# Two sequences stacked on the partitions for the rotary embedding: two 64-row products in two PSUM banks, on a constants' part that ACT writes first

## The chip, the core and the metric

The kernel runs on one core of one Trainium2 chip. A core has five engines that run their own instruction streams and wait for each other by semaphores: PE (TensorE, matmuls, whose results go to the eight PSUM banks), ACT (ScalarE), DVE (VectorE), POOL (GpSimd) and SP (SyncE, which here only issues DMA transfers). The metric is the device time of one execution in microseconds.

## What is computed

The input is 16 sequences of 256 tokens with 128 features, in float32. The output is x + attn(xn) + ffn(xn), with xn the layer norm of x. The attention part is a gated unit with a local quadratic and a global linear branch; the lines that matter here:

```
x = _ln(x, ln1_w, ln1_b)
qk = _silu(x @ Wqk.T + bqk)                                   # 32 features
v = _silu(x @ Wv.T + bv)                                      # 256 features
heads = qk[..., None, :] * gamma + beta                       # four heads of 32
quad_q, lin_q, quad_k, lin_k = map(_rope, (heads 0 to 3))     # rotary embedding
quad_att = einsum(qq, qkk) / 64 + bias                        # in groups of 64 tokens
quad_out = einsum(relu(quad_att) ** 2, v)
lin_kv = einsum(lk, v) / n;  lin_out = einsum(lq, lin_kv)
out = _silu(x @ Wg.T + bg) * (quad_out + lin_out)
out = _ln(out @ Wo.T + bo, ln2_w, ln2_b)
```

The feed-forward part mixes each token with the one before it, and gives sigmoid(xr Wr) * (relu(xk Wk)^2 Wv). The rotary embedding turns pairs of features by an angle that depends on the position: x1 cos - x2 sin and x2 cos + x1 sin.

## The kernel before

The work is cut into eight units of 512 tokens, that is two sequences (NB = 2, SEQ = 256), with tokens or features on the 128 partitions. All buffers are placed by hand, every wait is written out, and each engine has one program: a prologue, then a loop over the units `for u in range(units)`, in which the early stages of unit u + 1 are worked between the late stages of unit u. What stands in a program's text is the order of the engine; there is no scheduler. When unit 0's input is normalized, split in a high and a low part (xhi, xlo) and projected, the loop begins.

The rotary embedding as it stands: the weights Wqk are projected twice, once with the two halves of the features swapped, so that one matmul gives qk on partitions 0 to 31 and the swapped qk on 32 to 63 (project_qk, lines 911 to 917). ACT's silu (L690) writes both to s, 64 partitions by 512 columns. Z holds s times the table of cosines and signed sines on partitions 0 to 63 (POOL's L333, for unit 0 DVE's L605), and the bare table on partitions 64 to 127, loaded once by SP (L247). One matmul of Z with a 128x128 matrix of gammas and betas then gives all four rotated heads for the 512 columns (rotary_heads, L934), because beta's part only needs the table. The result, p_heads, fills PSUM bank 2. ACT copies it out: kl (L704, both keys), qb (L707, queries), lqs (L711), after which one DMA moves the quadratic keys to kb and another the linear queries. The constants for gamma and beta are built by POOL at the start (L383).

PE's loop has the order scores (L962), transposes of the linear keys (linear_keys, L969), transposes of the next unit's input (L902), keys of the feed-forward part (L977), receptance (L987), the next unit's qk projection (L906 to L909), keys by values (L997), quadratic (L1005) and linear (L1014) attention, the next unit's rotary product (L934) and gate projection, the feed-forward values (L1024), the output projection (L1035), and the next unit's value projection (L944 to L946). The last unit leaves out the next unit's parts.

ACT's loop: silu of the values (L741), relu of the scores (L746), the next unit's xhi (L684), squares of the scores (L757), relu of the keys (L763), the receptance's tanh (L769), silu of the next qk (L690), the evacuation of keys by values (kvs, L776), the next but one input's normalization (L676), the bias written to the output's bank (L798), the heads' copies, silu of the gate (L723), and the bias written into the banks of the values (L732), on which L944 waits.

The PSUM banks before: 0 and 1 attention and values; 2 the transposed keys, keys by values, and p_heads; 3 and 4 gate; 5 receptance and feed-forward; 6 the output; 7 the scores and qk.

Of the kernel before, what the change touches and what calls it, by code (L numbers as in the profile page):

```python
# [12 lines left out]
P = 128  # L13
SEQ = 256
# [18 lines left out]
W_QK, W_V, W_G, W_O, W_R, W_K, W_F = 0, 64, 320, 576, 832, 960, 1088  # L33
W_ALL = 1216

V_LN1W, V_LN1B, V_MUR, V_MUK, V_BG, V_BQK, V_HEADS = 0, 1, 2, 3, 4, 6, 7
V_ALL = 11
# [8 lines left out]
def block_kernel(nc, x, weights, vectors, rows, consts, out):  # L46
# [8 lines left out]
    with ExitStack() as ctx:  # L55
# [14 lines left out]
        heads = sb("heads", [P, 4 * QK])  # L70
        mhalf = sb("mhalf", [P, 2, NT])
# [43 lines left out]
        s = sb("s", [2 * QK, UNIT])  # L115
        Z = sb("Z", [P, NB, SEQ])
# [35 lines left out]
        p_column, p_row = ps[:, 7, 0:EC + 1], ps[:, 2, E:2 * E]  # L152
        p_last = [p_o, p_k]

# [4 lines left out]
        row_loaded, w_rest_loaded, rope_loaded = sem("row_loaded"), sem("w_rest_loaded"), sem("rope_loaded")  # L159
# [56 lines left out]
        def _(sp):  # L216
# [22 lines left out]
            def store(n):  # L239
# [6 lines left out]
            lower = consts[2 * QK:P, C_ROPE:C_ROPE + SEQ]  # L246
            sp.dma_start(Z[2 * QK:P, :, :], lower.unsqueeze(1).to_broadcast([P - 2 * QK, NB, SEQ])  # L247
                         ).then_inc(rope_loaded, 16)
# [28 lines left out]
        def _(pool):  # L277
# [104 lines left out]
            for h in range(4):  # L382
                pool.tensor_scalar(heads[:, h * QK:(h + 1) * QK], cst[:, C_HEADEYE:C_HEADEYE + QK],  # L383
                                   vec[:, V_HEADS + h:V_HEADS + h + 1], None, ALU.mult
                                   ).then_inc(heads_built, 1)
# [36 lines left out]
        def _(dve):  # L422
# [161 lines left out]
            def output_means():  # L584
# [18 lines left out]
            dve.wait_ge(s_ready, 1)  # L603
            dve.wait_ge(cst_loaded, 16)
            dve.tensor_tensor(Z[0:2 * QK, :, :], s[:].rearrange("p (b n) -> p b n", b=NB),  # L605
                              rope[0:2 * QK, :].unsqueeze(1).to_broadcast([2 * QK, NB, SEQ]),
                              ALU.mult).then_inc(Z_ready, 1)
# [63 lines left out]
        def _(act):  # L671
# [14 lines left out]
            def silu_qk(n):  # L686
                act.wait_ge(qk_done, n + 1)
                if n:
                    act.wait_ge(Z_ready, n)
                act.activation(s[:], p_qk[0:2 * QK, :], ACT.Silu, bias=pbias[0:2 * QK, EC:EC + 1]  # L690
                               ).then_inc(s_ready, 1)

            def first_heads():
                act.wait_ge(heads_done, 1)
                act.activation(kb[QK:2 * QK, :], p_heads[2 * QK:3 * QK, :], ACT.Identity).then_inc(k_copied, 16)
                act.activation(qb[0:2 * QK, :], p_heads[0:2 * QK, :], ACT.Identity).then_inc(heads_ready, 1)
                act.activation(kl[2 * QK:P, :], p_heads[2 * QK:P, :], ACT.Identity).then_inc(heads_ready, 1)
                act.activation(lqs[0:QK, :], p_heads[0:QK, :], ACT.Identity).then_inc(heads_ready, 1)

            def move_heads(n):  # L700
# [3 lines left out]
                act.activation(kl[2 * QK:P, :], p_heads[2 * QK:P, :], ACT.Identity).then_inc(heads_ready, 1)  # L704
                act.wait_ge(lq_ready, n)
                act.wait_ge(scores_done, n)
                act.activation(qb[0:2 * QK, :], p_heads[0:2 * QK, :], ACT.Identity).then_inc(heads_ready, 1)  # L707
# [3 lines left out]
                act.activation(lqs[0:QK, :], p_heads[0:QK, :], ACT.Identity).then_inc(heads_ready, 1)  # L711
# [115 lines left out]
            for u in range(units):  # L827
# [11 lines left out]
                high_kv(u)  # L839
                if u == 0:  # L840
                    centre_output()
# [21 lines left out]
        def _(pe):  # L863
# [3 lines left out]
            def warm_up():  # L867

                pe.wait_ge(idle_ready, 1)
                for i in range(WARM):  # L870
                    pe.matmul(ps[:, (0, 1, 6)[i % 3], :], idle[:],  # L871
# [33 lines left out]
            def project(n, dst, at):  # L905
                pe.matmul(dst, whi[:, at:at + P], xhi[:], start=True, stop=False)  # L906
                pe.matmul(dst, wlo[:, at:at + P], xhi[:], start=False, stop=False)  # L907
                pe.wait_ge(xlo_ready, n + 1)
                return pe.matmul(dst, whi[:, at:at + P], xlo[:], start=False, stop=True)  # L909

            def project_qk(n):
# [5 lines left out]
                project(n, p_qk, W_QK).then_inc(qk_done, 1)  # L917

            def project_gate(n):
                if n:  # L920
                    pe.wait_ge(xnT_ready, n + 1)
                    pe.wait_ge(kr_ready, n)
                for c in range(EC):
                    project(n, p_g[:, c, :], W_G + c * P).then_inc(g_done, 1)

            def rotary_heads(n):
                if n:
                    pe.wait_ge(kv_ready, NB * n)
                else:
                    pe.wait_ge(heads_built, 4)  # L930
                    pe.wait_ge(rope_loaded, 16)
                    pe.wait_ge(row_ready, 1)
                pe.wait_ge(Z_ready, n + 1)
                pe.matmul(p_heads, heads[:], Z[:].rearrange("p b n -> p (b n)"), start=True, stop=True  # L934
# [192 lines left out]
```

## Time and profile before

| | us |
|---|---|
| Median of 3 runs | 128.41 (128.25 to 128.83) |
| The profiled execution, its own time | 129.74 |
| Its span, first to last instruction | 127.1 |
| PE busy | 119.8 (94% of the span) |
| ACT busy | 94.5 (74%) |
| DVE busy | 90.7 (71%) |
| POOL busy | 83.4 (66%) |

The profile shows one execution. Busy time alone doesn't tell what sets the end; the chain of waits does: it is followed back from the last instruction, at each step to what released that instruction, or to the one before it on its engine. Matmuls overlap in the records, so the time that a group of them holds the engine is read from where the next group begins. A matmul in float32 is two instructions in the records; the projections and the linear attention run in float32r and are one each.

### The profile page before, as it was taken

The numbers are of one execution on the slowest core, as the hardware profiler recorded it, in microseconds if no ns is written. First come the engines' busy times: TensorE is split into PE (matmuls) and PEld (weight loads), VectorE is DVE, ScalarE is ACT, GpSimd is POOL, SyncE is SP. The second block draws the span as 40 slices with busy tenths as digits, with TensorE's granted clock in tenths as the row PEclk, the third lists the DMA queues.
The fourth block names the chain that finished last, engine by engine and source line by source line (L and its number), as shares of the span: only waits on it lengthen the run. The fifth ranks groups of instructions, "written<-read, shape, count | busy, mean of one in ns | idle before, by whom it ended". The sixth has DMA issues, their size and how long they took to land.

```text
span 127.1 us, 3007 instructions
## 1 busy us (share of the span) xinstructions
PE 119.8 (94%) x963; PEld 94.7 (75%) x963; DVE 90.7 (71%) x301; ACT 94.5 (74%) x194; POOL 83.4 (66%) x101
## 2 busy tenths in 40 slices
PE   6979999999999999999999999999999999999950
PEld 2445777788689978797679868997779767986940
DVE  0677997799757974887667875797485666478573
ACT  1638798996889788877889598978887783877240
POOL 5456349964995499476976499449948736665061
PEclk9999999999999999999999999999999999999996
DMA  4964320024021602033202502030204011100202
GB/s 113 286 128 160 95 103 8 0 71 139 5 85 30 166 11 88 14 95 101 60 27 53 154 8 83 21 103 0 83 10 104 19 41 41 46 0 0 85 0 85
DMA packets 12545, 8.64 MB, mean 68 GB/s; under 512 B 2193, under 2 KB 10898, under 8 KB 12530
## 3 DMA queue, kind: packets, MB, share of 16 engines
q1 hardware_dynamic: 10672, 6.80, 18.3%
q10 hardware_dynamic: 1858, 1.66, 5.2%
q8 instruction: 7, 0.11, 0.4%
q14 instruction: 8, 0.07, 0.2%
HBM read 5.36 MB, written 2.11 MB: 59 GB/s over the span
## 4 chain that ended last, share of the span: by engine, by line
PE 82%; ACT 10%; issue 4%; DVE 2%; ACTq 0%; POOL 0%; DVEq 0%; POOLq 0%
PE ps L1005 11%; PE ps L1035 9%; PE ps L997 6%; PE ps L977 6%; PE ps L987 6%; PE ps L934 5%; PE ps L871 4%; PE ps L902 4%; PE ps L909 4%; PE ps L1024 4%; PE ps L906 3%; PE ps L962 3%; PE ps L907 3%; PE ps L944 3%; PE ps L1014 3%
## 5 line engine op out<-in xcount | busy, mean ns | idle before, releaser
L344 POOL TENSOR_TENSOR lqs<-qb,lqs 32x512 fp32r<-32x512 f32 x8 | 10.3, 1293 | 13.4 <-ACT lqs L711 10.5
L1005 PEld LDWEIGHTS ps<-a,v 128*128 128x128 f32 x128 | 14.9, 191 | 3.3 <-issue 3.3
L1005 PE MATMUL ps<-a,v 128*128 128x128 f32 x128 | 16.4, 281 | 0.0
L1035 PE MATMUL ps<-wo,gated 128*128 128x128 f32 x128 | 15.7, 276 | 0.1
L1035 PEld LDWEIGHTS ps<-wo,gated 128*128 128x128 f32 x128 | 14.9, 192 | 0.3 <-issue 0.3
L374 POOL TENSOR_TENSOR rstd<-var,mhalf 128x4 f32<-128x4 f32 x7 | 7.1, 1018 | 10.6 <-DVE var L548 10.6
L527 DVE TENSOR_TENSOR gated<-ps,g 128x512 f32<-128x512 f32 x14 | 9.0, 686 | 7.1 <-PE ps L1014 7.1
L367 POOL TENSOR_TENSOR rest<-ffn,xb 128x512 f32<-128x512 f32 x8 | 10.2, 1280 | 5.4 <-DVE ffn L535 4.8
L906 PE MATMUL ps<-xhi,whi 128*128 128x512 f32 x24 | 12.9, 538 | 0.7 <-issue 0.7
L741 ACT ACTIVATE v<-ps 128x512 f32<-128x512 f32 x16 | 9.4, 594 | 5.1 <-PE ps L946 4.4
L296 POOL TENSOR_TENSOR rstd<-var,mhalf 128x8 f32<-128x8 f32 x7 | 11.6, 1655 | 1.8 <-DVE var L442 1.5
L723 ACT ACTIVATE g<-ps,pbias 128x512 f32<-128x512 f32 x16 | 10.8, 676 | 0.9 <-issue 0.5
L516 DVE SCALAR_TENSOR_TENSOR kvs<-ps,kvs 32x256 fp32r<-32x256 f32 x16 | 6.7, 419 | 6.7 <-ACT kvs L776 6.5
L987 PEld LDWEIGHTS ps<-w,xr 128*128 128x128 f32 x64 | 8.4, 191 | 3.8 <-issue 3.7
L554 DVE SCALAR_TENSOR_TENSOR Y<-o,rstd,rest 128x128 f32<-128x128 f32 x32 | 10.7, 395 | 0.0
L333 POOL TENSOR_TENSOR Z<-s,cst 64x512 f32<-64x512 f32 x7 | 8.8, 1263 | 2.4 <-ACT s L690 2.4
L353 POOL TENSOR_TENSOR xb<-X,row 128x512 f32<-128x512 f32 x8 | 10.2, 1273 | 0.0
L944 PE MATMUL ps<-whi,xhi 128*128 128x256 f32 x32 | 9.7, 302 | 0.2 <-ACT ps L732 0.2
L676 ACT ACTIVATE xa<-X,shift,rstd 128x128 f32<-128x128 f32 x24 | 9.8, 483 | 0.0
L909 PE MATMUL ps<-xlo,whi 128*128 128x512 f32 x24 | 9.6, 399 | 0.0
L326 POOL TENSOR_TENSOR step<-xnT 128x512 f32<-128x512 f32 x8 | 8.3, 1032 | 2.0 <-DVE xnT L469 2.0
L907 PE MATMUL ps<-xhi,wlo 128*128 128x512 f32 x24 | 9.4, 392 | 0.0
(108 smaller groups left out, 314.7 us busy)
## 6 DMA issues: line engine op xcount, KB each, us to landing
X<-in_x SPq DMA_DIRECT2D x7, 256.0 KB, 4.5
Q<-ratio_rows SPq DMA_DIRECT2D x7, 256.0 KB, 3.4
out_y<-Y SPq DMA_DIRECT2D x7, 256.0 KB, 2.2
lqs<-lqs ACTq DMA_DIRECT2D x8, 64.0 KB, 2.0
ratio_rows<-qT SPq DMA_DIRECT2D x28, 0.5 KB
kb<-kl ACTq DMA_DIRECT2D x7, 64.0 KB, 2.0
w<-in_weights SPq DMA_DIRECT2D x1, 320.0 KB, 9.8
w<-in_weights SPq DMA_DIRECT2D x1, 288.0 KB, 3.4
```

What stands on the lines that cost most here:

```text
L296: pool.tensor_tensor(rstd[n % 2][:], var[n % 2][:], mhalf[:], ALU.pow).then_inc(rstd_ready, 1)
L344: pool.tensor_tensor(lqs[QK:2 * QK, :], qb[0:QK, :], lqs[0:QK, :].bitcast(F32), ALU.subtract).then_inc(lq_ready, 1)
L353: pool.tensor_tensor(xb[:], X[u % NX][:], ln2b.unsqueeze(1).to_broadcast([P, NT, D]), ALU.add).then_inc(xb_ready, 1)
L554: dve.scalar_tensor_tensor(out=Y[u % 2][:, t, :], in0=o1[:, t, :], scalar=rstd3[:, t:t + 1], in1=rest[:, t * D:(t + 1) * D], op0=ALU.mult, ...
L723: act.activation(g[n % 2][:, c, :], p_g[:, c, :], ACT.Silu, bias=pbias[:, c:c + 1]).then_inc(g_ready, 1)
L906: pe.matmul(dst, whi[:, at:at + P], xhi[:], start=True, stop=False)
L907: pe.matmul(dst, wlo[:, at:at + P], xhi[:], start=False, stop=False)
L909: return pe.matmul(dst, whi[:, at:at + P], xlo[:], start=False, stop=True)
L944: pe.matmul(dst, xhi[:, at], whi[:, wv], start=False, stop=False, skip_group_check=True)
L987: last = pe.matmul(p_r[:, tile(t)], xr[:].rearrange("p b n -> p (b n)")[:, tile(t)], w[:, W_R:W_R + D], start=True, stop=True)
L1005: pe.matmul(p_att[:, c, tile(t)], v[:, t, c * P:(c + 1) * P], a2[:, t, :], start=(t == 0), stop=False, skip_group_check=True)
L1035: last = pe.matmul(bank[:, tile(t)], gated[:, c, tile(t)], wo[:, c, :], start=False, stop=(c == EC - 1), skip_group_check=True)
```

## The change

Two sequences now lie one above the other on the partitions. The weights of qk and swapped qk stand twice side by side, so that the projection gives the same 64 rows on partitions 0 to 63 and 64 to 127. ACT's silu takes the first sequence's columns from the lower half and the second's from the upper half, in two instructions of 64x256, so s and Z are 128 partitions by 256 columns, and Z is one product of 128x256. The rotary product becomes two matmuls of 64 rows, one for each sequence, which write 256 columns in banks 6 and 7. Beta's part no longer goes through Z: it is the same for every unit, so PE computes it once in the prologue (rotated_offsets), DVE copies it to SBUF (offsets), and from unit 1 on ACT writes it into the two banks before the product, which adds to it (head_offsets, start=False). For unit 0 the product adds to what rotated_offsets left in PSUM. SP's load of Z's lower half goes away, the weights have 64 more columns, and POOL builds betas and heads with two products in place of four.

The banks are dealt out anew: p_heads in 6 and 7, the output in bank 2, and the transposed keys, keys by values, receptance and feed-forward products all in bank 5. That brings other waits: the transposes of the keys wait for the last unit's feed-forward result, receptance for DVE's copy of the keys, keys by values for the tanh, and the scores of unit 0 for all four copies of its heads, since bank 7 holds one of them.

```diff
         p_att = p_v = ps[:, 0:2, :]
-        p_lk = p_kv = p_heads = ps[:, 2, :]
+        p_heads = ps[:, 6:8, 0:SEQ]
-        p_r = p_ffn = ps[:, 5, :]
-        p_o = ps[:, 6, :]
+        p_lk = p_r = p_kv = p_ffn = ps[:, 5, :]
+        p_o = ps[:, 2, :]
         p_scores = p_qk = ps[:, 7, :]
...
-            sp.dma_start(Z[2 * QK:P, :, :], lower.unsqueeze(1).to_broadcast([P - 2 * QK, NB, SEQ])
-                         ).then_inc(rope_loaded, 16)
...
             def rotary_inputs(n):
-                pool.wait_ge(s_ready, n + 1)
+                pool.wait_ge(s_ready, NB * (n + 1))
                 if n:
                     pool.wait_ge(heads_done, n)
-                pool.tensor_tensor(Z[0:2 * QK, :, :], s[:].rearrange("p (b n) -> p b n", b=NB),
-                                   rope[0:2 * QK, :].unsqueeze(1).to_broadcast([2 * QK, NB, SEQ]),
-                                   ALU.mult).then_inc(Z_ready, 1)
+                pool.tensor_tensor(Z[:], s[:], rope, ALU.mult).then_inc(Z_ready, 1)
...
-            dve.wait_ge(s_ready, 1)
+            dve.wait_ge(offsets_done, 1)
+            dve.tensor_copy(offsets[:], p_heads[:, 0, :]).then_inc(offsets_ready, 1)
+            dve.wait_ge(s_ready, NB)
             dve.wait_ge(cst_loaded, 16)
...
+            dve.tensor_tensor(Z[:], s[:], rope, ALU.mult).then_inc(Z_ready, 1)
...
-                act.activation(s[:], p_qk[0:2 * QK, :], ACT.Silu, bias=pbias[0:2 * QK, EC:EC + 1]
-                               ).then_inc(s_ready, 1)
+                for b in range(NB):
+                    at = slice(b * 2 * QK, (b + 1) * 2 * QK)
+                    act.activation(s[at, :], p_qk[at, b * SEQ:(b + 1) * SEQ], ACT.Silu,
+                                   bias=pbias[at, EC:EC + 1]).then_inc(s_ready, 1)
+
+            def head_offsets(n):
...
+                act.wait_ge(s_ready, NB * (n + 1))
+                act.wait_ge(offsets_ready, 1)
+                act.activation(p_heads, offsets[:].unsqueeze(1).to_broadcast([P, NB, SEQ]), ACT.Identity
+                               ).then_inc(seeds_ready, 1)
...
                 high_kv(u)
+                if u + 1 < units:
+                    head_offsets(u + 1)
...
+            def rotated_offsets():
+                pe.wait_ge(betas_built, 1)
+                pe.wait_ge(s_ready, NB)
+                for b in range(NB):
+                    at = slice(b * 2 * QK, (b + 1) * 2 * QK)
+                    last = pe.matmul(p_heads[:, b, :], betas[at, :], rope[at, :], start=True, stop=True)
+                last.then_inc(offsets_done, 1)
+
             def rotary_heads(n):
-                if n:
-                    pe.wait_ge(kv_ready, NB * n)
+
+                if n:
+                    pe.wait_ge(seeds_ready, n)
                 else:
...
                 pe.wait_ge(Z_ready, n + 1)
-                pe.matmul(p_heads, heads[:], Z[:].rearrange("p b n -> p (b n)"), start=True, stop=True
-                          ).then_inc(heads_done, 1)
+                for b in range(NB):
+                    at = slice(b * 2 * QK, (b + 1) * 2 * QK)
+                    last = pe.matmul(p_heads[:, b, :], heads[at, :], Z[at, :], start=False, stop=True,
+                                     skip_group_check=True)
+                last.then_inc(heads_done, 1)
...
-                    pe.wait_ge(heads_ready, 1)
-                else:
-                    pe.wait_ge(heads_ready, 3 * u + 2)
+                pe.wait_ge(heads_ready, 3 * (u + 1))
...
             def linear_keys(u):
-                pe.wait_ge(heads_ready, 3 * (u + 1))
+                if u:
+                    pe.wait_ge(ffn_ready, u)
+                else:
+                    pe.wait_ge(xnT_ready, 1)
...
             def receptance(u):
-                if u:
-                    pe.wait_ge(ffn_ready, u)
-                else:
-                    pe.wait_ge(xnT_ready, 1)
+                pe.wait_ge(lk_ready, u + 1)
...
                 pe.wait_ge(v_ready, 2 * (u + 1))
-                pe.wait_ge(lk_ready, u + 1)
+                pe.wait_ge(rt_ready, u + 1)
...
             project_gate(0)
+            rotated_offsets()
             rotary_heads(0)
```

Three places in the order of the instructions show it. On PE, in the prologue behind the gate's projection (names: xn is the normalized input, cst the table of constants), before:

```order
L909 MATMUL ps<-xlo,whi 128x512 [waits xlo_ready]
L934 MATMUL ps<-Z,heads 128x512 [waits row_ready,Z_ready,rope_loaded,heads_built]
L894 MATMUL ps<-cst,xn 128x128 [waits xn_ready,xlo_ready]
L894 MATMUL ps<-cst,xn 128x128 [waits xn_ready] x3
L944 MATMUL ps<-whi,xhi 128x256 [waits vbias_ready]
L945 MATMUL ps<-wlo,xhi 128x256
```
After, two products of betas with the table stand ahead of the rotary product, which has become two and waits for DVE's copy of the first:

```order
L932 MATMUL ps<-xlo,whi 128x512 [waits xlo_ready]
L959 MATMUL ps<-cst,betas 128x256 [waits s_ready,betas_built]
L959 MATMUL ps<-cst,betas 128x256
L972 MATMUL ps<-Z,heads 128x256 [waits Z_ready,offsets_ready,heads_built]
L972 MATMUL ps<-Z,heads 128x256
L917 MATMUL ps<-cst,xn 128x128 [waits xn_ready,xlo_ready]
L917 MATMUL ps<-cst,xn 128x128 [waits xn_ready] x3
```
PE's stream got two instructions longer here, and the wait for offsets_ready goes through DVE and back. Every PE instruction behind them comes after that.

On PE, in unit 0, from the receptance (w, xr) to the keys by values (lk, v), before:

```order
L987 MATMUL ps<-w,xr 128x128 [waits mix_ready,xnT_ready]
L987 MATMUL ps<-w,xr 128x128 x3
L906 MATMUL ps<-xhi,whi 128x512 [waits a1_ready,xhi_ready]
L907 MATMUL ps<-xhi,wlo 128x512
L909 MATMUL ps<-xlo,whi 128x512 [waits xlo_ready]
L997 MATMUL ps<-v,lk 32x256 [waits lk_ready,v_ready]
L997 MATMUL ps<-v,lk 32x256 x7
```
and after:

```order
L1024 MATMUL ps<-w,xr 128x128 [waits mix_ready,lk_ready]
L1024 MATMUL ps<-w,xr 128x128 x3
L929 MATMUL ps<-xhi,whi 128x512 [waits a1_ready,xhi_ready]
L930 MATMUL ps<-xhi,wlo 128x512
L932 MATMUL ps<-xlo,whi 128x512 [waits xlo_ready]
L1034 MATMUL ps<-v,lk 32x256 [waits rt_ready,v_ready]
L1034 MATMUL ps<-v,lk 32x256 x7
```
Nothing has moved, but receptance now waits for lk_ready (DVE's copy) and the keys by values for rt_ready (ACT's tanh). The later units have the same with ffn_ready gone from receptance.

On ACT, in unit 1, from the qk silu (s) to the first copy of the heads (kl), before:

```order
L690 ACTIVATE s<-ps,pbias 64x512 [waits Z_ready,qk_done]
L776 ACTIVATE kvs<-ps 64x256 [waits att_done,kv_done]
L776 ACTIVATE kvs<-ps 64x256
L676 ACTIVATE xa<-X,shift,rstd 128x128 [waits xaT_done,shift_ready]
L676 ACTIVATE xa<-X,shift,rstd 128x128 x3
L798 ACTIVATE ps<-bo 128x512 [waits o1_ready,wo_ready]
L704 ACTIVATE kl<-ps 64x512 [waits k_copied,lk_done,heads_done]
```
and after:

```order
L696 ACTIVATE s<-ps,pbias 64x256 [waits Z_ready,qk_done]
L696 ACTIVATE s<-ps,pbias 64x256
L797 ACTIVATE kvs<-ps 64x256 [waits att_done,kv_done]
L797 ACTIVATE kvs<-ps 64x256
L704 ACTIVATE ps<-offsets 128x2x256 [waits offsets_ready,s_ready]
L680 ACTIVATE xa<-X,shift,rstd 128x128 [waits xaT_done,shift_ready]
L680 ACTIVATE xa<-X,shift,rstd 128x128 x3
L819 ACTIVATE ps<-bo 128x512 [waits o1_ready,wo_ready]
L722 ACTIVATE kl<-ps 64x512 [waits k_copied,lk_done,heads_done]
```
The silu is two instructions, and the copy of the offsets into PSUM stands between the evacuation kvs and the normalization xa.

## Rows read from the trace of the kernel before

**Rows 1.** Page, part 1: busy time, share of the span and instructions of each engine.
```profile
PE 119.8 (94%) x963; PEld 94.7 (75%) x963; DVE 90.7 (71%) x301; ACT 94.5 (74%) x194; POOL 83.4 (66%) x101
```

**Rows 2.** Chain of waits by time, unit 3: start us, us, what.
```profile
57.46 0.62 PE ps L962 x16
...
61.47 1.00 PE ps L997 x16
...
62.47 1.98 PE ps L1005 x16
...
64.94 0.86 PE ps L934 x2
...
68.07 1.79 PE ps L1035 x16
...
71.27 0.61 PE ps L962 x16
```

**Rows 3.** Timeline, unit 3: start, us, engine, line, operation, count [idle before <-releaser].
```profile
58.67 0.28 DVE L510 COPY lk<-ps 128x128 f32<-128x128 f32 x1
...
59.72 1.05 PE L987 MATMUL ps<-w,xr 128*128 128x128 f32 x8
...
60.91 0.60 ACT L769 ACTIVATE rt<-ps 128x512 f32<-128x512 f32 x1
...
61.40 1.07 PE L997 MATMUL ps<-v,lk 128*32 128x256 f32 x16
...
62.54 0.78 ACT L776 ACTIVATE kvs<-ps 64x256 fp32r<-64x256 f32 x2 [0.33 <-PE ps L997]
...
64.77 0.58 ACT L798 ACTIVATE ps<-bo 128x512 f32<-128x512 f32 x1
...
65.83 0.59 ACT L704 ACTIVATE kl<-ps 64x512 f32<-64x512 f32 x1 [0.48 <-PE ps L934]
...
68.83 1.11 ACT L732 ACTIVATE ps<-row 128x512 f32<-128x512 f32 x2
...
69.61 0.36 PE L944 MATMUL ps<-whi,xhi 128*128 128x256 f32 x1
```

**Rows 4.** Timeline, the head of the program.
```profile
10.68 0.68 ACT L690 ACTIVATE s<-ps,pbias 64x512 f32<-64x512 f32 x1 [0.36 <-PE ps L909]
...
11.40 0.68 DVE L605 TENSOR_TENSOR Z<-s,cst 64x512 f32<-64x512 f32 x1 [0.81 <-ACT s L690]
...
12.23 1.10 PE L934 MATMUL ps<-Z,heads 128*128 128x512 f32 x2 [0.25 <-DVE Z L605]
...
15.12 0.69 PE L962 MATMUL ps<-qb,kb 128*64 128x64 f32 x16
...
15.28 0.59 ACT L698 ACTIVATE lqs<-ps 32x512 fp32r<-32x512 f32 x1
...
15.92 0.43 PE L969 MATMUL ps<-cst,kl 32*128 32x32 f32 x4
```

**Rows 5.** Timeline, the end of unit 0.
```profile
20.64 0.78 ACT L776 ACTIVATE kvs<-ps 64x256 fp32r<-64x256 f32 x2 [0.35 <-PE ps L997]
...
24.55 0.59 ACT L704 ACTIVATE kl<-ps 64x512 f32<-64x512 f32 x1
...
28.14 0.19 PEld L944 LDWEIGHTS ps<-whi,xhi 128*128 128x128 f32 x1 [0.37 <-ACT ps L732]
```

**Rows 6.** Timeline, the end of unit 6 and the last unit.
```profile
106.21 1.02 PE L934 MATMUL ps<-Z,heads 128*128 128x512 f32 x2
...
107.27 0.60 ACT L704 ACTIVATE kl<-ps 64x512 f32<-64x512 f32 x1 [2.02 <-PE ps L934]
...
115.88 1.07 PE L997 MATMUL ps<-v,lk 128*32 128x256 f32 x16
...
115.98 0.60 ACT L769 ACTIVATE rt<-ps 128x512 f32<-128x512 f32 x1 [0.29 <-PE ps L987]
```

**Rows 7.** Groups by line and shape: busy us, mean ns | idle before.
```profile
L648 DVE TENSOR_TENSOR gated<-ps,g 128x256 f32<-128x256 f32 x4 | 1.4, 418 | 1.2 <-PE ps L1014 1.2
```

More of the change, by code:

```diff
@@ L30 @@
 EPS = 1e-5
[L33 to L37, printed above, removed]
+W_QK, W_V, W_G, W_O, W_R, W_K, W_F = 0, 128, 384, 640, 896, 1024, 1152
+W_ALL = 1280
+V_LN1W, V_LN1B, V_MUR, V_MUK, V_BG, V_BQK, V_HEADS, V_BETAS = 0, 1, 2, 3, 4, 6, 7, 11
+V_ALL = 15
 R_BV, R_BO, R_LN2W, R_LN2B = 0, 256, 384, 512
@@ L381, in _ @@
             pool.wait_ge(vec_loaded, 16)
[L382 to L385, printed above, removed]
+            eye = cst[:, C_HEADEYE:C_HEADEYE + QK].unsqueeze(1).to_broadcast([P, 4, QK])
+            for tile, at, built in ((betas, V_BETAS, betas_built), (heads, V_HEADS, heads_built)):
+                pool.tensor_tensor(tile[:].rearrange("p (h j) -> p h j", h=4), eye,
+                                   vec[:, at:at + 4].unsqueeze(2).to_broadcast([P, 4, QK]), ALU.mult
+                                   ).then_inc(built, 1)
             rstds(1)
@@ L703, in move_heads @@
                 act.wait_ge(k_copied, 16 * n)
-                act.activation(kl[2 * QK:P, :], p_heads[2 * QK:P, :], ACT.Identity).then_inc(heads_ready, 1)
+                act.activation(by_sequence(kl[2 * QK:P, :]), p_heads[2 * QK:P, :, :],
+                               ACT.Identity).then_inc(heads_ready, 1)
                 act.wait_ge(lq_ready, n)
                 act.wait_ge(scores_done, n)
-                act.activation(qb[0:2 * QK, :], p_heads[0:2 * QK, :], ACT.Identity).then_inc(heads_ready, 1)
+                act.activation(by_sequence(qb[0:2 * QK, :]), p_heads[0:2 * QK, :, :],
+                               ACT.Identity).then_inc(heads_ready, 1)
                 act.wait_ge(heads_ready, 3 * n + 1)
@@ L710, in move_heads @@
                 act.wait_ge(att_done, EC * n)
-                act.activation(lqs[0:QK, :], p_heads[0:QK, :], ACT.Identity).then_inc(heads_ready, 1)
+                act.activation(by_sequence(lqs[0:QK, :]), p_heads[0:QK, :, :],
+                               ACT.Identity).then_inc(heads_ready, 1)
             def copy_queries(n):
@@ L870, in warm_up @@
                 for i in range(WARM):
-                    pe.matmul(ps[:, (0, 1, 6)[i % 3], :], idle[:],
+                    pe.matmul(ps[:, i % 3, :], idle[:],
                               idle[:].unsqueeze(1).to_broadcast([P, NT, P]), start=True, stop=True)
@@ L903, in transposes, with project @@
                 last.then_inc(xaT_done, 1)
-            def project(n, dst, at):
-                pe.matmul(dst, whi[:, at:at + P], xhi[:], start=True, stop=False)
-                pe.matmul(dst, wlo[:, at:at + P], xhi[:], start=False, stop=False)
+            def project(n, dst, high, low):
+                pe.matmul(dst, high, xhi[:], start=True, stop=False)
+                pe.matmul(dst, low, xhi[:], start=False, stop=False)
                 pe.wait_ge(xlo_ready, n + 1)
-                return pe.matmul(dst, whi[:, at:at + P], xlo[:], start=False, stop=True)
+                return pe.matmul(dst, high, xlo[:], start=False, stop=True)
             def project_qk(n):
@@ L1108 @@
     bqk, gamma, beta = np.asarray(L0_attn_bqk), np.asarray(L0_attn_gamma), np.asarray(L0_attn_beta)
-    vectors[0:2 * QK, V_BQK] = np.concatenate([bqk, bqk[swap]])
-    heads = np.concatenate([gamma.T, gamma.T[swap], beta.T, beta.T[swap]])
-    vectors[:, V_HEADS:V_HEADS + 4] = heads[:, [1, 0, 2, 3]]
+    order = [1, 0, 2, 3]
+    for b in range(NB):
+        at = slice(b * 2 * QK, (b + 1) * 2 * QK)
+        vectors[at, V_BQK] = np.concatenate([bqk, bqk[swap]])
+        vectors[at, V_HEADS:V_HEADS + 4] = np.concatenate([gamma.T, gamma.T[swap]])[:, order]
+        vectors[at, V_BETAS:V_BETAS + 4] = np.concatenate([beta.T, beta.T[swap]])[:, order]
     away = np.minimum(np.abs(np.arange(P) - (GROUP - 1)), MAX_REL)
```

45 lines of the change are left out of this document (27 added, 18 removed).

## Prediction

> **What bounds the kernel now.** I read the page's busy times first: PE is busy 94% of the span [rows 1]. Then the chain of waits in order of time [rows 2]: from one unit's scores (L962, 57.46 us) to the next unit's (71.27 us) the chain is PE group behind PE group, 13.81 us a unit, and so it is in units 1 to 5. There only a shorter PE stream, or a wait put into it, changes the time. The timeline then shows the places where another engine stands in the chain: the head, where PE waits for DVE and ACT [rows 4]; the end of unit 0, where ACT works without a gap and PE waits for its bias copies [rows 5]; the end of unit 6, where ACT waits for the rotary product and PE then for ACT; and the last unit, where PE has less work between a product and its evacuation [rows 6]. The change touches all of them. The sum is made on the profiled execution of 129.74 us (span 127.1); the median of the runs shown is 128.41, and I add the difference to that.
>
> **The rotary product itself.** Before, its two instructions of 512 columns take 0.86 us [rows 2], or 0.215 us per 256 columns. After, there are four instructions of 256 columns, two for each 64-row tile. The trace has no two row tiles in flight together, so the streaming lies between 0.86 us (one after another) and 2 x 0.215 = 0.43 us (side by side). The nearest row is L997, four 32-column tiles: its sixteen instructions of 256 columns would need 16 x 0.215 = 3.44 us one by one and hold the chain for 1.00 us. That is 4 x 0.215 = 0.86 us, full overlap, and 0.14 us for the switch into tiles. The switch out shows behind it: the sixteen instructions of L1005 take 1.98 us, the same sixteen shapes of L1035, with no tiles ahead, 1.79; so 0.19 us. I take full overlap: 0.43 + 0.14 + 0.19 = 0.76 us, 0.10 less than before. The other end is 1.19, or 0.33 more. The Trainium skill ("TensorE: Matmul & The Clock Gate", Part 3: Packing small matmuls) says that four row tiles of 32 rows ran 3.07 times as fast as one by one; no run here shows row tiles, and by that the side-by-side value holds. "TensorEngine Tiling (Array Packing)", Key Properties, in the same skill says that a change of tiling mode drains the engine, which speaks against splitting one short product; the 0.33 us above agree with it and eat most of the 0.43 us.
>
> **Bank 5 now carries one thing after another.** The transposed keys, the receptance, the keys-by-values and the feed-forward products share it, so two waits move into PE's stream. Receptance waits for DVE's copy L510, over at 58.67 + 0.28 = 58.95 us, and starts at 59.72 [rows 3]: nothing, with 0.77 us of cover. Keys-by-values (L997) waits for ACT's tanh (L769): 60.91 + 0.60 = 61.51 us, and 0.04 us from ACT to PE, as between L698's end at 15.87 and L969 at 15.92 [rows 4]. L997 starts at 61.40, so it comes **0.15 us later in every unit**, and what is queued behind it on PE with it.
>
> **ACT.** The silu becomes two of 64x256. Two such, the kvs pair, take 0.78 us [rows 3] against 0.68 of the one [rows 4]; with the bias operand I allow 0.2 us more. It lies in the 0.33 us that ACT waits before kvs; without that cover kvs would move by 0.2. The new copy of the constants' part is a 128x512 write into PSUM like L798, 0.58 us [rows 3]; of the pair L732, 1.11 us for two, the second adds 0.52, and 0.52 is what I take. It goes between kvs and L798, and ACT idles 0.48 us ahead of kl (L704), so that cover is just used up. Unit by unit: kvs at 62.54 + 0.15; L798 at 64.77 + 0.15 + 0.52 = 65.44; kl, 0.52 to 0.62 later, at about 66.00, which is 0.17 after its old 65.83. The chain kl to L732 has no slack, so the first bias copy ends at 68.83 + 0.17 + 0.59 = 69.59, and PE may start L944 at 69.63. PE itself arrives at 69.61 + 0.15 - 0.10 = 69.66. So a unit costs **0.05 us more**, and if ACT loses another 0.1 it costs that too; a shorter rotary product gains nothing here, because ACT is level with PE. Units 1 to 5: 5 x 0.05 = 0.25 us, bounds -0.3 and +0.75.
>
> POOL's product for Z has half the columns; the rotary product follows back to back in the chain [rows 2] and doesn't wait for Z now, so this is worth nothing. The removed load of Z's lower half, the two multiplications for four that build the constants, and the 64 columns more of weights lie under the warm-up: nothing, either way by less than 0.1 us.
>
> **The head.** Before [rows 4]: silu 10.68, Z (L605) from 11.40 to 12.08, rotary 12.23 to 13.33, four copies on ACT until 15.28 + 0.59 = 15.87, L969 at 15.92; the scores L962 ran under these copies, at 15.12. After: the two silus end at about 11.6. PE's idle time ahead of the product begins at 12.23 - 0.25 = 11.98, with the tail of the gate's last projection before it, so I let the constants' product start at 11.9, its second halves at 12.12. An instruction of 512 columns is done 1.02 - 0.43 = 0.59 us after its start [rows 6], one of 256 columns 0.215 earlier, 0.38; so this one is done at 12.50. DVE copies 128x256 (0.42, as L648 [rows 7]) and only then multiplies Z (0.42, started at most 0.07 early), ready at 13.35. The rotary pair starts at 13.40 and is done at 13.40 + 0.22 + 0.38 = 14.00: **0.67 us** later than 13.33. The copies end that much later. And the scores now wait for all four copies, since bank 7 holds half of the product: their 0.62 us [rows 2] stand between the last copy and L969 instead of under it. L969 comes 0.67 + 0.62 = **1.29 us** later. If the tiles run one by one, both products add 0.43 more.
>
> **Unit 0's end.** ACT has no gap from kvs at 20.64 to kl at 24.55 and on to the bias copies that PE waits for 0.37 us at 28.14 [rows 5]. The new copy lies in that stretch: **0.52 us**, with 0.05 for the tanh, 0.57.
>
> **Unit 6's end.** ACT waits 2.02 us for the rotary product and starts kl at 107.27 [rows 6]; the copy is hidden there. The product starts at 106.21 + 0.15 + 0.14 = 106.50 and its second halves 0.215 later, done after 0.38 at 107.10, against 107.23: **-0.1 us**.
>
> **The last unit** has no projection between receptance and L997. Its tanh starts at 115.98, when the receptance is done, and ends at 116.58; L997 starts at 115.88 now and at 116.62 then [rows 6]: **0.74 us**, all on the chain.
>
> **Sum:** 1.29 + 0.57 + 0.25 - 0.1 + 0.74 = 2.75 us. The profiled execution would take 132.5 us, the median 128.41 + 2.75, rounded 131.1 us.
>
> **The rivals.** (1) The row tiles run one after another. The head costs 0.86 more, units 1 to 5 cost 0.15 + 0.33 = 0.48 each (2.4 for 0.25), unit 6 gives +0.3: 2.75 + 0.86 + 2.15 + 0.4 = 6.2 us, 134.6. For it: no row shows row tiles. Against: column tiles overlap fully. (2) Half overlap: the second instruction of a tile must start before the other tile's first, so three steps of 0.215 us instead of two. Head 0.43 more, middle units 0.15 + 0.12 = 0.27 each, unit 6 0.2 more: 2.75 + 0.43 + 1.1 + 0.2 = 4.5 us, 132.9. The skill's Part 3 named above says that matmuls start and end in program order, which would do this; L997's four tiles in 0.86 us speak against it here. (3) **Faster than before:** ACT is not level with PE after all, and the switches vanish behind the waits of neighbours. Then a unit could gain up to 0.43 us, seven times 3.0, against 2.6 for head, unit 0 and tail: 128.0 us. It decides from a gain of 0.37 us a unit; but kl would have to start 0.2 us before ACT is free of L798, and the tanh wait alone takes 0.15. (4) The head is cheaper than I think, because ACT's stretch in unit 0 takes up part of the delay: 1 us less in all, 130.1; with a small gain per unit as well, within 0.5% of 128.41, which is about what a measurement of this kernel can tell from no change. (5) The change doesn't do what it says, because the rotary product then waits for the copy of the constants: the copy starts some 0.7 us after kvs, at 63.4, and is done near 64.0, while PE reaches the product at 64.94 [rows 2] or later; so no.
>
> **How the numbers follow.** Forecast, 129.9 to 132.0 us: 0.63. Half overlap 0.14, one by one 0.14, cheap middle or head within 0.5%: 0.05, faster 0.03, and 0.01 for the rest. The range runs from 129.8 to 133.2: it takes in half overlap and leaves out rival 1 and the small or negative ones, about 0.2. Faster by over 0.5% 0.03, within 0.05, slower 0.92.
>
> **What would show it.** In the profile after: the unit period of units 1 to 5 between 13.8 and 13.95 us; PE waiting for ACT's tanh before keys-by-values, 0.1 to 0.2 us in each unit and 0.7 in the last; no idle time of ACT ahead of the kl copy; the four rotary instructions in two pairs, 0.43 us of streaming; the first keys' transposes (L969) near 17.2 us instead of 15.92; unit 1's value projection (L944, 28.14 us) near 30.0. I am wrong if the pairs don't overlap (period above 14.2 us), if the tanh wait is hidden, or if the head's delay doesn't reach unit 1.

## The result and the profile after

| | before | after |
|---|---|---|
| Median of the runs, us | 128.62 (128.25 to 128.85) | 135.37 (133.76 to 136.59) |
| Ratio to before, 95% interval | | 1.0425 [1.0361, 1.0488] |
| The profiled execution, us | 129.74 | 134.34 |
| Its span | 127.1 | 132.3 |

The forecast was 131.1 us, the range 129.8 to 133.2: slower, as forecast, but by 4.2% and not by 2%. (Two of the four runs after were slower at a lower granted clock, 0.98 where the others had 0.99; the ratio leaves them out, the median doesn't.) The two profiled executions differ by 4.60 us, where the sum had 2.75.

Page, part 1, against [rows 1]:
```profile
PE 120.1 (91%) x983; PEld 95.6 (72%) x983; DVE 90.7 (69%) x302; ACT 101.2 (76%) x209; POOL 79.2 (60%) x99
```
PE has 0.3 us more to do and its share falls from 94% to 91%: PE doesn't work longer, it waits. ACT has 6.7 us more.

Chain of waits, unit 3, against [rows 2] (start us, us, what):
```profile
60.45 0.61 PE ps L999 x16
...
63.90 0.60 ACT rt L790
64.64 1.07 PE ps L1034 x16
...
68.17 0.63 PE ps L972 x4
68.80 0.43 PE ps L929
69.23 0.23 PE ps L930
...
74.60 0.62 PE ps L999 x16
```
From scores to scores it is 14.15 us instead of 13.81, so in all of units 1 to 5, and ACT's tanh (L790) now stands in the chain ahead of keys-by-values (L1034). The rotary product, four instructions, holds the chain for 0.63 us instead of 0.86. The timeline, first whole and then cut to 68.6 to 68.7 us, shows how they lie:
```profile
68.10 0.70 PE L972 MATMUL ps<-Z,heads 64*128 64x256 f32 x4
...
68.42 0.38 PE L972 MATMUL ps<-Z,heads 64*128 64x256 f32 x2
```
They start two by two, so the two row tiles do run side by side; but the pairs are 0.32 us apart, and not the 0.215 of one instruction's streaming.

Timeline of unit 3, against [rows 3]:
```profile
62.71 1.05 PE L1024 MATMUL ps<-w,xr 128*128 128x128 f32 x8
...
63.90 0.59 ACT L790 ACTIVATE rt<-ps 128x512 f32<-128x512 f32 x1
...
64.64 1.07 PE L1034 MATMUL ps<-v,lk 128*32 128x256 f32 x16 [0.18 <-ACT rt L790]
...
65.77 0.78 ACT L797 ACTIVATE kvs<-ps 64x256 fp32r<-64x256 f32 x2 [0.28 <-PE ps L1034]
...
66.58 0.60 ACT L704 ACTIVATE ps<-offsets 128x512 f32<-128x512 f32 x1
67.11 1.64 ACT L680 ACTIVATE xa<-X,shift,rstd 128x128 f32<-128x128 f32 x4
...
68.66 0.58 ACT L819 ACTIVATE ps<-bo 128x512 f32<-128x512 f32 x1
...
69.26 0.59 ACT L722 ACTIVATE kl<-ps 64x512 f32<-64x512 f32 x1
...
72.27 1.11 ACT L753 ACTIVATE ps<-row 128x512 f32<-128x512 f32 x2
...
72.92 0.39 PE L983 MATMUL ps<-whi,xhi 128*128 128x256 f32 x1
```
The tanh ends at 63.90 + 0.59 = 64.49, and L1034 starts 0.15 us later, not 0.04. From kvs to L819 ACT takes 68.66 - 65.77 = 2.89 us, before 64.77 - 62.54 = 2.23; there is no idle time left ahead of kl. And the first bias copy ends at 72.86, just ahead of the value projection L983 at 72.92, which therefore waits for it.

Timeline of the head, against [rows 4]:
```profile
10.51 0.97 ACT L696 ACTIVATE s<-ps,pbias 64x256 f32<-64x256 f32 x2 [0.37 <-PE ps L932]
...
11.74 0.70 PE L959 MATMUL ps<-cst,betas 64*128 64x256 f32 x4
...
12.49 0.42 DVE L608 COPY offsets<-ps 128x256 f32<-128x256 f32 x1 [2.08 <-PE ps L959]
...
12.83 0.41 DVE L611 TENSOR_TENSOR Z<-s,cst 128x256 f32<-128x256 f32 x1
...
13.39 0.70 PE L972 MATMUL ps<-Z,heads 64*128 64x256 f32 x4 [0.95 <-DVE Z L611]
...
14.19 0.59 ACT L709 ACTIVATE kb<-ps 32x512 f32<-32x512 f32 x1 [1.43 <-PE ps L972]
...
16.05 0.59 ACT L715 ACTIVATE lqs<-ps 32x512 fp32r<-32x512 f32 x1
...
16.89 0.69 PE L999 MATMUL ps<-qb,kb 128*64 128x64 f32 x16 [0.79 <-ACT lqs L715]
...
17.51 0.43 PE L1009 MATMUL ps<-cst,kl 32*128 32x32 f32 x4
```
Product, DVE's copy, Z and rotary product follow each other as forecast. That the rotary product starts at 13.39 for 13.40 is in part luck: this execution reached the silu at 10.51, the one before at 10.68. The four copies come behind it, and the scores 0.25 us behind the last copy's end at 16.64. Counted from the silu, the first transposes come after 17.51 - 10.51 = 7.00 us instead of 15.92 - 10.68 = 5.24, so the head costs 1.76 us.

The end of unit 0, against [rows 5], and unit 6 with the last unit, against [rows 6], in the timeline:
```profile
30.44 0.39 PE L983 MATMUL ps<-whi,xhi 128*128 128x256 f32 x1 [0.85 <-ACT ps L753]
...
111.30 0.59 ACT L722 ACTIVATE kl<-ps 64x512 f32<-64x512 f32 x1 [1.15 <-PE ps L972]
...
116.87 0.69 PE L999 MATMUL ps<-qb,kb 128*64 128x64 f32 x16
...
119.90 0.60 ACT L790 ACTIVATE rt<-ps 128x512 f32<-128x512 f32 x1 [0.29 <-PE ps L1024]
...
120.64 1.07 PE L1034 MATMUL ps<-v,lk 128*32 128x256 f32 x16 [0.78 <-ACT rt L790]
```
In the kernel before, PE's own row at the end of unit 0 was this; the 0.37 us of [rows 5] are the weight load's:
```profile
28.14 0.39 PE L944 MATMUL ps<-whi,xhi 128*128 128x256 f32 x1 [0.18 <-ACT ps L732]
```
So PE's wait for the bias copies there goes from 0.18 to 0.85 us, and the whole tanh stands in the last unit's chain.

By the starts of the first keys' transposes (L969, now L1009), of the scores of each unit, and of the last keys-by-values:

| place | forecast, us | the two traces |
|---|---|---|
| head, to the first transposes | +1.29 | 17.51 - 15.92 = +1.59 |
| unit 0's end, to unit 1's scores | +0.57 | 32.05 - 29.76 - 1.59 = +0.70 |
| units 1 to 5 | +0.25 | 70.78 - 69.07 = +1.71 |
| unit 6 | -0.1 | 14.04 - 14.13 = -0.09 |
| last unit, scores to keys-by-values | +0.74 | 3.77 - 2.92 = +0.85 |
| sum | +2.75 | +4.76 |

The last output stores are issued at 129.22 instead of 124.46 us, again +4.76. Of the 2.01 us that were missing, 1.46 are in the five middle units, 0.34 us each where 0.05 was forecast.

### The profile page after: what moved, and what is told of

Same layout as the page of the kernel before. It is cut to its first block, busy times and chain, and to the rows that moved or that the text cites. A ratio compares the mean times of both kernels' runs of the same rounds, so it can differ in the third digit from the quotient of the medians.

```text
span 132.3 us, 3067 instructions
## 1 busy us (share of the span) xinstructions
PE 120.1 (91%) x983; PEld 95.6 (72%) x983; DVE 90.7 (69%) x302; ACT 101.2 (76%) x209; POOL 79.2 (60%) x99
## 4 chain that ended last, share of the span: by engine, by line
PE 67%; ACT 18%; issue 7%; DMA 3%; DVE 2%; ACTq 0%; DVEq 0%
PE ps L1042 10%; PE ps L1072 10%; PE ps L1034 6%; ACT a L778 4%; PE ps L1061 4%; PE ps L999 4%; PE ps L929 4%; ACT rt L790 4%; PE ps L925 4%; DMA vec<-in_vectors 3%; PE ps L972 3%; PE ps L983 3%; PE ps L932 3%; PE ps L930 3%; PE ps L1051 3%
## 5 line engine op out<-in xcount | busy, mean ns | idle before, releaser
L929 PE MATMUL ps<-xhi,whi 128*128 128x512 f32 x24 | 10.8, 452 | 0.7 <-issue 0.7
L1024 PEld LDWEIGHTS ps<-w,xr 128*128 128x128 f32 x64 | 8.4, 191 | 3.8 <-issue 2.4
L983 PE MATMUL ps<-whi,xhi 128*128 128x256 f32 x32 | 9.8, 307 | 0.9 <-ACT ps L753 0.9
L1034 PE MATMUL ps<-v,lk 128*32 128x256 f32 x128 | 8.6, 383 | 2.0 <-ACT rt L790 2.0
```

What stands on the lines that cost most here:

```text
L929: pe.matmul(dst, high, xhi[:], start=True, stop=False)
L983: pe.matmul(dst, xhi[:, at], whi[:, wv], start=False, stop=False, skip_group_check=True)
L1034: last = pe.matmul(p_kv[r * QK:(r + 1) * QK, 0:E], lk[:, 2 * b + t, :], v[:, 2 * b + t, :], start=(t == 0), stop=(t == 1))
```

## The experiments

The account to be tested (A where an expectation uses letters): a middle unit loses about 0.25 us to the wait for the tanh and 0.1 to ACT, whose bias copies are as late as PE; the row tiles gain nothing; the head loses to the constants' product with its copy and to the scores' wait. The rivals put the same time on one other cause each. The heads differ from one profile to the next even where their programs are the same (first scores at 16.59 us in experiment 3, 16.89 in the changed kernel, 18.84 in experiment 6), so each experiment is read from its unit periods (scores to scores) beside its ratio to the kernel before, run on the same chip.

**1. The tanh wait alone, in the kernel before.**
```diff
                 pe.wait_ge(lk_ready, u + 1)
+                pe.wait_ge(rt_ready, u + 1)
```


> The kernel before, in which the keys by values also wait for the tanh (ACT L769), as they do after the change; nothing else differs. Theory A (after its trace: the tanh ends 0.15 us after PE could have begun, and the switch into 32-column tiles, 0.10 us, only starts when the wait is over): 0.1 us in unit 0, 0.25 us in each of units 1 to 6, 0.78 us in the last, together +2.4 us. Theory B (the switch goes on while PE waits, the hand-over is 0.04 us; as predicted): 0.15 us a unit and 0.74 in the last, +1.7 us. Theory C (the middle units became longer through the row tiles and banks, not the wait): only the last unit, +0.8 us.

Ratio 1.0176 [1.0100, 1.0252], period 14.08 us in units 1 to 6 (+0.27). From scores to keys-by-values it is 4.26 us for 4.01, and 3.77 for 2.92 in the last unit, both exactly as in the changed kernel. Timeline, unit 3:
```profile
61.27 0.59 ACT L769 ACTIVATE rt<-ps 128x512 f32<-128x512 f32 x1
...
62.01 1.07 PE L998 MATMUL ps<-v,lk 128*32 128x256 f32 x16 [0.18 <-ACT rt L769]
```
Again 0.15 us from the tanh's end to PE. One wait, without anything else of the change, costs 0.25 us a unit, 0.85 in the last, and so more than all that was forecast for the middle. The ratio alone, 1.3 to 3.2 us, could not tell theory A (2.4) from theory B (1.7); the periods do. Unit 0 took 15.16 us for 14.65, 0.51 more where 0.1 was expected; 0.33 of that is a wait of PE for DVE (xk, ahead of L977) that the kernel before doesn't show there.

**2. The scores' wait alone, in the kernel before.** Unit 0 only.
```diff
-                    pe.wait_ge(heads_ready, 1)
+                    pe.wait_ge(heads_ready, 3)
```


> The kernel before, in which the scores of unit 0 wait for all copies of the heads (heads_ready 3 for 1), as after the change. Theory A (the delay of the head goes through to the end): the scores' 0.62 us move onto the chain, with 0.2 us from the last copy to the first product, +0.8 us. Theory B (ACT's gapless stretch at the end of unit 0 takes up a delay of PE): between 0 and +0.3 us.

Ratio 1.0061 [1.0009, 1.0113], which is 0.8 us, with 0.1 to 1.5 in its interval; all later periods 13.81. Timeline of the head:
```profile
9.93 0.69 ACT L690 ACTIVATE s<-ps,pbias 64x512 f32<-64x512 f32 x1 [0.37 <-PE ps L909]
...
14.52 0.59 ACT L698 ACTIVATE lqs<-ps 32x512 fp32r<-32x512 f32 x1
...
15.36 0.69 PE L962 MATMUL ps<-qb,kb 128*64 128x64 f32 x16 [0.93 <-ACT lqs L698]
```
The scores start 0.25 us after the copy's end here too, so that is the price of this wait and not of the new product. The 0.62 us of the scores plus 0.21 more than the assumed 0.04 is 0.83. From the silu to L969 it takes 15.98 - 9.93 = 6.05 us instead of 5.24, so 0.81. From L969 to unit 1's scores it then takes 0.19 us less than in the kernel before (13.65 for 13.84), so 0.62 us are left there: nearer to theory A (0.8) than to B (0 to 0.3).

**3. Keys-by-values in a bank of its own** (bank 4, with the feed-forward keys), so that it doesn't wait for the tanh; the last output bank moves to bank 3.
```diff
-        p_lk = p_r = p_kv = p_ffn = ps[:, 5, :]
+        p_lk = p_r = p_ffn = ps[:, 5, :]
-        p_k = ps[:, 4, :]
+        p_k = p_kv = ps[:, 4, :]
...
-                pe.wait_ge(rt_ready, u + 1)
+                pe.wait_ge(lk_ready, u + 1)
+                pe.wait_ge(kr_ready, u + 1)
```


> The changed kernel with keys by values in bank 4, beside the feed-forward keys, so that they wait for the relu of those (done 0.5 us earlier) and not for the tanh; the last unit's second output half moves to bank 3 for that. Theory A (the tanh wait is most of what the middle units lost): period 13.90 us for 14.15, last unit 0.78 shorter, 2.3 us less than the changed kernel. Theory C (row tiles, banks and ACT's copy made the middle longer): 0.8 us less, from the last unit alone, period 14.1 or more.

Ratio 1.0145 [1.0069, 1.0221]. Periods 13.91 (-0.24), unit 0 14.93 (-0.23), keys-by-values 4.01 and 2.92 us behind the scores as before the change. Over the program, by the periods, that is 0.23 + 5 x 0.24 + 0.25 + 0.85 = 2.5 us of the 4.8. Timeline, unit 3:
```profile
63.37 1.07 PE L1035 MATMUL ps<-v,lk 128*32 128x256 f32 x16
...
71.00 1.11 ACT L753 ACTIVATE ps<-row 128x512 f32<-128x512 f32 x2
...
71.65 0.39 PE L983 MATMUL ps<-whi,xhi 128*128 128x256 f32 x1
```
No idle time stands ahead of L1035 any more. The first bias copy ends at 71.59 and L983 starts at 71.65: ACT still sets the last 0.10 us over 13.81.

**4. No copy of the constants' part on ACT**; the product starts anew, so that from unit 1 on beta's part is missing in the heads. In place of the copy the product waits for the silu and the last unit's copies of the heads.
```diff
-                    head_offsets(u + 1)
...
-                    last = pe.matmul(p_heads[:, b, :], heads[at, :], Z[at, :], start=False, stop=True,
+                    last = pe.matmul(p_heads[:, b, :], heads[at, :], Z[at, :], start=(n > 0), stop=True,
```


> The changed kernel without ACT's copy of the constants' part into PSUM (head_offsets): from unit 1 on the rotary product starts anew, so beta's part is left out of the heads there. Theory A (the copy costs only where ACT has no gap): 0.09 us in each of units 1 to 5, 0.55 us in unit 0, 1.0 us less than the changed kernel. Theory D (the copy, through the bias copies that PE waits for, sets the longer period): 0.3 us a unit and 0.6 us in unit 0, 2.1 us less.

Ratio 1.0332 [1.0244, 1.0420]. Unit 0 14.66 (-0.50), middle periods 14.04 (-0.12). The copy costs 0.50 us in unit 0, where 0.52 was forecast, and a tenth in the others, where the tanh wait is the larger part. Together with experiment 3 nothing of the middle units is left over: 0.34 = 0.24 + 0.10.

**5. The constants' part earlier in the prologue**: its first half and DVE's copy ahead of the projections, the second half where it was.
```diff
             transposes(0)
+            rotated_offsets(0)
...
-            rotated_offsets()
+            rotated_offsets(1)
```


> The changed kernel in which the constants' part is computed and copied to SBUF for the first sequence ahead of the qk projection, where PE waits 0.73 us anyway, and only the second sequence's part stays behind the gate's projection. So unit 0's product waits for Z alone, and not for PE, DVE and PE again. Theory A (this round trip is the head's first delay and goes through to the end): the product is done about 1.0 us earlier, 0.9 us less than the changed kernel. Theory B (a delay of the head is taken up at the end of unit 0): 0 to 0.3 us less.

Ratio 1.0337 [1.0256, 1.0418]; the first scores come at 15.94 instead of 16.89, all periods stay. Timeline of the head:
```profile
10.06 0.41 DVE L607 COPY offsets<-ps 128x256 f32<-128x256 f32 x1
...
12.36 0.78 PE L972 MATMUL ps<-Z,heads 64*128 64x256 f32 x4
...
13.24 0.59 ACT L709 ACTIVATE kb<-ps 32x512 f32<-32x512 f32 x1 [0.19 <-PE ps L972]
```
The copies start at 13.24 for 14.19, 0.95 us earlier by the clock of the profile. Counted from the silu, which this execution reached at 10.79, they start 2.45 us behind it instead of 3.68. So the constants' round through DVE costs about 1.2 us of the head, and what is left there, 16.55 - 10.79 = 5.76 us to the first transposes for 5.24 before the change, is less than the scores' wait of experiment 2.

**6. The switch into column tiles ahead of the wait**: a 32-column product, whose result nobody reads, is put ahead of the wait for the tanh.
```diff
+                pe.matmul(ps[0:QK, 6, SEQ:SEQ + QK], lk[:, 0, :], v[:, 0, 0:QK], start=False, stop=True,
+                          skip_group_check=True)
                 pe.wait_ge(rt_ready, u + 1)
```


> The changed kernel with one small product of 32 columns ahead of the keys by values, in the same 32-column tiles but into columns that nobody reads, placed before the wait for the tanh. Theory A (PE pays 0.10 us for the switch into tiles after the wait has ended): the switch now lies in the wait, 0.10 us a unit, 0.6 to 0.8 us less in all. Theory B (the 0.14 us from ACT's end to PE's start is the hand-over of the semaphore itself): no change, 0 to +0.2 us.

Ratio 1.0375 [1.0291, 1.0458], which tells nothing beside 1.0425. In the trace the period is 14.07 (-0.08) and keys-by-values 4.17 us behind the scores (-0.09; in the last unit 3.68, -0.09). Timeline, unit 3:
```profile
65.60 0.59 ACT L790 ACTIVATE rt<-ps 128x512 f32<-128x512 f32 x1
...
66.09 0.25 PE L1030 MATMUL ps<-v,lk 128*32 128x32 f32 x2
...
66.25 1.07 PE L1036 MATMUL ps<-v,lk 128*32 128x256 f32 x16
```
L1036 starts 0.06 us after the tanh's end, not 0.15, so 0.09 of the 0.10 us that theory A expects are gained. But the edit changed two things, and the switch into tiles is not the one that pays. In the changed kernel the wait for the tanh is an instruction of its own in PE's queue (PEldq), 0.05 us long, at its line, L1030:
```profile
L1030 PEldq EVENT_SEMAPHORE  x8: 51/51/51, 21.0 to 120.5; - x8
```
In this run no such instruction stands at the wait's line, L1032: the small product has taken over the wait for the values, and the keys-by-values' own weight load carries the wait for the tanh. Two starts of [rows 4] tell the two things apart. L934 starts at 12.23, 0.15 us after Z's end (11.40 + 0.68); the form of the products doesn't change there, and its wait is an instruction of its own (L933). L969 starts at 15.92, 0.05 us after L698's end; the form (rows * columns of the array in use) changes from 128*64 to 32*128, and its wait has no instruction at its line, L967. So the 0.09 us go with the wait's own instruction, with or without a change of tiles; no run changed that alone.

The switch itself shows where PE doesn't wait, in the kernel before:
```profile
61.08 0.40 PE L909 MATMUL ps<-xlo,whi 128*128 128x512 f32 x1
```
L997 starts at 61.40, 0.32 us later, where projections follow each other at 0.23. That TensorE drains at a change of tiling mode is what the Trainium skill says ("TensorEngine Tiling (Array Packing)", Key Properties), and the trace agrees, at 0.09 us here.

**7. No row tiles**: the same two products with weights padded with zeros to 128 rows.
```diff
-                    last = pe.matmul(p_heads[:, b, :], heads[at, :], Z[at, :], start=False, stop=True,
+                    last = pe.matmul(p_heads[:, b, :], padded[:, b, :], Z[:], start=False, stop=True,
```


> The changed kernel with the rotary product of each sequence as a full 128-row product of 256 columns, with weights that are zero in the other sequence's 64 rows: the same results and layout, no row tiles. Theory A (side by side saves 0.43 us and the switches take 0.3 to 0.4 back): period up by 0.03 to 0.1 us where PE is the bound, unit 0's product 0.25 us later, in all +0.3 to +0.8 us. Theory C (the row tiles' switches made the middle longer): period below 14.0, at least 0.8 us less.

Ratio 1.0459 [1.0358, 1.0559], which tells nothing beside 1.0425; periods 14.15 as in the changed kernel. Timeline, unit 3:
```profile
69.66 0.72 PE L1057 MATMUL ps<-lqs,kvs 96*128 96x256 f32 x4
...
70.22 1.03 PE L978 MATMUL ps<-Z,padded 128*128 128x256 f32 x4
...
71.31 0.39 PE L937 MATMUL ps<-xhi,wlo 128*128 128x512 f32 x1
```
From the start of the linear attention to the second projection it is 71.31 - 69.66 = 1.65 us without row tiles. The changed kernel has 1.62 there in its timeline (67.45 to 69.07). Side by side saves 0.43 us of streaming (an estimate, two times 0.215), and what comes with the row tiles takes back 0.40. Of that, 0.10 lies between the two pairs (0.32 for 0.215), the rest ahead of the product and behind it, where the mode changes; no run takes it apart. And since ACT's bias copies are as late as PE, not even the 0.03 us arrive.

**8. Experiments 3 and 5 together.**


> Both repairs in one: keys by values in bank 4 and the constants' part ahead of the qk projection. If the two losses are separate, as theory A has it, the gains add up, 2.3 + 0.9 = 3.2 us less than the changed kernel, about 131 us, still some 2 us above the kernel before (unit 0's scores behind all copies, ACT's copy in unit 0, the rest). If one takes up the other, less than 2.6 us less.

Ratio 1.0161 [1.0085, 1.0237]; periods 13.91, unit 0 14.93, first scores at 15.94: by the trace each edit brings what it brought alone. The ratio isn't below that of experiment 3, 1.0145; with intervals of 0.8% to each side it can't show the 1 us between them.

**9. Experiment 8 with the copy of the constants' part on DVE**, between its half of kvs and its product with the gate, where it waited for PE.
```diff
-                    head_offsets(u + 1)
...
+                    dve.tensor_copy(p_heads, offsets[:].unsqueeze(1).to_broadcast([P, NB, SEQ])
+                                    ).then_inc(seeds_ready, 1)
                     gate(u)
```


> The last version (keys-by-values in bank 4, constants' part computed early) with the copy of the constants' part moved from ACT to DVE, into the 1.0 us that DVE waits ahead of its product with the gate (66.13 us in that version's profile). If the bias copies on ACT are what PE still waits for in the middle units (0.09 us) and at the end of unit 0, the middle periods fall from 13.91 to 13.78-13.82 us and unit 0 from 14.93 to 14.3-14.5, together about 1.0 to 1.2 us, with the first scores still near 15.9 us: some 130.0 us in the median, level with the kernel before to 1.2% above it. If instead the ACT copy costs nothing there and the periods are set by PE's switches into and out of row tiles, the middle periods stay at 13.91 and only unit 0 moves: 130.6. If the product then waits for DVE's copy, the idle time ahead of L972's line names DVE, and periods rise above 13.91.

Ratio 1.0000 [0.9966, 1.0033]; periods 13.81 throughout, unit 0 14.41 (14.65 before the change). Timeline, unit 3:
```profile
63.71 0.67 DVE L642 COPY ps<-offsets 128x512 f32<-128x512 f32 x1
...
64.80 1.29 DVE L531 TENSOR_TENSOR gated<-ps,g 128x512 f32<-128x512 f32 x2 [0.41 <-PE ps L1055]
...
68.59 1.11 ACT L758 ACTIVATE ps<-row 128x512 f32<-128x512 f32 x2
...
69.56 0.36 PE L986 MATMUL ps<-whi,xhi 128*128 128x256 f32 x1
```
DVE's product still waits 0.41 us for PE behind the copy, so the copy costs nothing there. The first bias copy ends at 69.18, 0.38 us ahead of PE: PE alone sets the unit, as in the kernel before. The expectation of 13.78 to 13.82 us and "level with the kernel before" held; the 130.6 us of its rival didn't come. With these waits gone, the change is worth nothing: the same period to 0.01 us, with ACT out of the way, so not even the 0.03 us of experiment 7 arrive. Unit 0's scores still wait for all copies here. No version tried beats the kernel before.

## Why the prediction was wrong

**The step that failed** is the sum for a middle unit: "PE itself arrives at 69.61 + 0.15 - 0.10 = 69.66. So a unit costs 0.05 us more". All its terms were too kind. The tanh wait was sized at 0.15 us, with a hand-over of 0.04 read at L969, whose weight load carries its wait; it measured 0.25 (experiments 1 and 3), because the wait for the tanh is an instruction of its own and PE then starts 0.15 us behind ACT. [Rows 4] had that figure too, between Z and L934. The rotary product's -0.10 was -0.03: the tiles run side by side as forecast, and product and first projection take 0.63 + 0.43 = 1.06 us of the chain against 0.86 + 0.23 = 1.09, so what comes on top of the streaming is 0.40 us, not 0.33. And ACT lost 2.89 - 2.23 = 0.66 us between kvs and L819, not 0.52, on top of starting kvs 0.24 later. That ACT is level with PE was right, and it is the reason why the losses add up: with the tanh wait gone, 0.10 us stay. So the middle cost 1.71 us in place of 0.25; the other terms of the sum were off by 0.6 in all.

**The head** was right in its chain and 0.30 us short by the clock of the profiles, 0.47 (1.76 for 1.29) counted from the silu. The two 64-row products took longer to the next engine's start: 0.75 us from the constants' product to DVE's copy (11.74 to 12.49) where 0.60 was forecast, and 0.80 from the rotary product to the first copy of the heads (13.39 to 14.19) where the forecast has 0.60 to its end. And the scores start 0.25 and not 0.04 us after the copies. That is the wait again: in unit 0 two wait instructions of their own stand ahead of them in PE's queue, one behind the other (L994 and L995):
```profile
L994 PEldq EVENT_SEMAPHORE  x1: 51/51/51, 16.7 to 16.7; - x1
L995 PEldq EVENT_SEMAPHORE  x8: 51/51/51, 16.8 to 115.5; - x8
```

**Unit 0's end**: +0.70 for +0.57. The copy's share was right (0.50 by experiment 4); the tanh took 0.23 there (experiment 3), forecast at 0.05.

**The last unit**: 0.85 for 0.74, the difference being the 0.09 us of the wait instruction, and 0.02.

**Unit 6** came out as forecast, -0.09, but for a wrong reason. The 14.13 us of the kernel before hold one slow DMA issue on ACT's queue, 0.94 us where others take 0.51, after which ACT idles 0.50 us. In the profile of experiment 2 that unit takes 13.81; set against that, the changed kernel's 14.04 is a loss of 0.23, the tanh again.

**What held**: slower, and by these places; full overlap of the two row tiles, so rivals 1 and 2 fall, though their 134.6 and 132.9 us lie nearer to the measured time than the forecast (rival 1 comes nearest by luck: it has the tiles one after another, and a unit 0.48 us longer); the receptance's wait for DVE's copy, which costs nothing (L1024 starts at 62.71, 0.86 us behind L1017's start at 61.85, as before); no idle time of ACT ahead of kl. The Trainium skill's figure for row tiles ("TensorE: Matmul & The Clock Gate", Part 3) stood for the side-by-side value, and the trace agrees that the tiles run together, as their instructions start two by two (68.10 and 68.42 us); the price that comes with them is what decides here. Of the signs that were named, the period between 13.8 and 13.95 us failed; the first transposes came at 17.51 for 17.2 and unit 1's value projection at 30.44 for 30.0. The sign for which the text promised to call itself wrong was a period above 14.2 us with tiles that don't overlap; the period came to 14.15 with tiles that do.

## What to carry to other kernels

Where a change puts a wait in front of a product, take the hand-over from a row of a product that waits in the same way, and look in the queue whether the wait is an instruction of its own. Row tiles for one short product are to be weighed with what comes on top of the streaming, 0.40 us here for 0.43 saved. When two engines are level, cost each one's loss to the next meeting point, and give the copy that the change adds to the engine that waits there.

## What the runs showed of the hardware

A product of 256 columns in each of two 64-row tiles, side by side, holds PE for 0.63 us, of which 0.43 is streaming by the estimate above, and the projection behind it for 0.43 instead of 0.23: 0.40 us in all for running in tiles. PE started 0.05 us after another engine's end where the product's weight load carried the wait (L969; 0.06 in experiment 6), 0.15 where one wait instruction stood ahead (L934, L972, L1034), and 0.25 with two (the first scores). The change into 32-column tiles takes 0.09 us where PE doesn't wait; behind a wait a change of form was over within the 0.05 us at L969. And the same DMA issue on ACT's queue took 0.51 us in most units and 0.94 once, after which ACT idled 0.50 us: a single profile can carry such a one-off, and a term of a sum ought not to rest on a stretch that doesn't repeat.
